# Three small moves in a hand-ordered pipeline: the softmax pieces, a copy of slots and a copy of values

## The chip, the cores and the metric

The kernel runs on one core of one Trainium2 chip. The metric is the device time of one execution in microseconds (us), read as the median of several runs. The profile is of one execution.

## The reference, cut to what matters

One layer of a transformer on 8 x 1024 tokens of 128 channels: `x + attention(norm(x)) + experts(norm(x))`. The attention is a windowed one with 64 positions, whose logits come out of two small networks on differences, and it is the part that the change touches:

```python
strain = disp_win - disp[:, :, :, None, :]                       # (B, 16 heads, T, 64, 16)
bond_act = gelu(strain @ W_strain + rel_emb @ W_pos)
bond_logits = (bond_act @ W_bond)[..., 0]
damage_act = gelu(strain @ W_dmg + b_dmg)
damage = sigmoid((damage_act @ W_dmg_out)[..., 0] + b_dmg_out[0])
logits = where(cmask, bond_logits - 10.0 * damage, -inf)
weights = softmax(logits, axis=-1)
out = einsum('bntd,bntde->bnte', weights, val_win)
```

The experts part routes each token to 8 of 160 small experts. Everything is float32.

## The kernel before, in words

A first stage norms the tokens and works out the routing, then come three phases: `attention(0)` for half of the tokens, `experts()`, and `attention(1)` for the other half. In `attention(0)` GpSimd also scatters the rows of tokens to the experts' slots, in `attention(1)` it gathers the experts' results back.

Each attention half is a loop over 16 steps `s` (numbered 0 to 15 and 16 to 31; a step is one chunk of 512 tokens and 8 of the 16 heads, so `par = s % 2` says which heads). A step has 16 items `n` (`NI = 16`), each a 128 x 4096 tile. For one item VectorE (DVE) or GpSimd (POOL, items 3, 7, 11 and 15, L954) makes the differences into a buffer, ScalarE (ACT) applies Gelu to it (L1021, L1023, in half 1 for items 6 and 14 L1017), and TensorE (PE) reduces it with eight matmuls into the logits in PSUM (L1190). DVE has one buffer for each of the three places in a group of four, so its item `n` waits until PE has finished item `n - 4`; GpSimd's two buffers let it run further ahead.

There is no scheduler. Each engine goes through `for n in range(NI)` in an order written out by hand, and semaphores join them. Work of earlier steps is placed at certain `n`, and a string of letters says which of it a step has. In step `s`:

- DVE, after its item: at n = 0, 4, 8, 12 it puts a group's logits into `lg` (L1111); at n = 6 it scales finished outputs (L1129, L1133); in half 1 it adds routed rows (L1064 to L1074) at n = 7 and n = 15; at n = 7, 8, 9, 10 it takes softmax piece j = 0 to 3 of the step before: it waits for `turned`, takes a maximum (L1120) and subtracts it (L1125), which counts `tokens_in` up.
- PE, after its item: at n = 4 to 7 it turns piece j = 0 to 3 into the one PSUM tile `ps_u` (L1230, L1236 for j = 0, L1238 for the others). Piece j may be turned only once DVE has read piece j - 1 (`tokens_in`). At n = 8 to 15 it turns eight pieces k = 0 to 7 of the `band` of the step before that into the same `ps_u` (L1253); k = 0 waits for all four pieces of the softmax (`tokens_in` at 4s). From n = 10 on it also multiplies with the values (L1158); the last two of these are done at n = 0 and 1 of the following step.
- ACT, after its item: at n = 9 it runs `bring`, a copy of 32 slot numbers per partition (L983), which GpSimd's `route` of the next step waits for; at n = 9 to 15 it copies the turned band k = 0 to 6 out of `ps_u` (L1037), k = 7 at n = 0 of the next step; at n = 12 it takes the exponential (L1029); at n = 1, 5, 9, 13 a Tanh (L1005), which waits for PE to have finished item n - 2.
- GpSimd, after each of its items: `route`, eight indirect DMAs (L933 in half 0, L942 in half 1); at n = 12 an addition of the output (L964); at n = 7 of even steps `spread`, which copies the values into `v_one` (L922) once PE has done the previous values, L1158 at n = 1 of the same step.

The softmax pieces on DVE and their partner on PE (half is written out in full below):

```python
if "s" in st and 7 <= n <= 10:                       # DVE
    j = n - 7
    dve.wait_ge(turned, 4 * (s - 1) + j + 1)
...
if some(4 * (s - 1) + j):                            # PE, at n = 4 + j
    pe.wait_ge(tokens_in, 4 * (s - 1) + j)
...
if some(4 * s if "s" in st else 0):                  # PE, at n = 8, ahead of band piece k = 0
    pe.wait_ge(tokens_in, 4 * s if "s" in st else 0)
```

Of the kernel before, what the change touches and what calls it, by code (L numbers as in the profile page):

```python
# [39 lines left out]
def moe_attention_layer(nc, x, w_dispT, w_val, relT, w_strain, w_pos, w_bond, w_dmg, b_dmg,  # L40
# [28 lines left out]
    with ExitStack() as ctx:  # L69
# [630 lines left out]
        def attention(half):  # L700
# [4 lines left out]
            first, end = half * NSTEP // 2, (half + 1) * NSTEP // 2  # L705
# [203 lines left out]
            def gpsimd(pool):  # L909
                if half == 0:  # L910
                    pool.memset(v_one[:], 1.0).then_inc(v_zeroed, 1)
                    pool.wait_ge(v_zeroed, 1)
                    pool.wait_ge(slots_zeroed, 16 * NCH)

                def spread(it):

                    pool.wait_ge(v_loaded, 16 * 2 * J * (it + 1))

                    if some(16 * it):
                        pool.wait_ge(av_done, 16 * it)  # L920
                        pool.sem_inc(held, 1)
                    pool.tensor_copy(v_one[:, :, :, 0:HS], v_raw[:].rearrange("p w (h e) -> p w h e", h=H))\  # L922
                        .then_inc(v_spread, 1)

                def route(s, par, j):

                    pool.wait_ge(slots_here, s + 1)
                    pool.sem_inc(held, 1)
                    if half == 0:
                        pool.wait_ge(rows_in, 16 * (s + 1))  # L930
                        pool.sem_inc(held, 1)
                        for i in range(j * TOPK, (j + 1) * TOPK):
                            pool.indirect_dma_start(  # L933
                                xslot_dram, bass.IndirectOffsetOnAxis(ap=slot_now[:, par, i:i + 1], axis=0),
                                xr[:, par, j, :], None).then_inc(scattered[par], 16)
                    else:

                        if some(s - first):
                            pool.wait_ge(sum_round, 2 * ROUND * (s - first - 1) + ROUND * (j // 2 + 1))
                            pool.sem_inc(held, 1)  # L940
                        for i in range(j * TOPK, (j + 1) * TOPK):
                            pool.indirect_dma_start(  # L942
                                yg[:, i, :], None, yslot_dram,
                                bass.IndirectOffsetOnAxis(ap=slot_now[:, par, i:i + 1], axis=0)).then_inc(gathered[j], 16)

                def step(s, it, par, st):
                    for n in range(NI):
                        cgrp, d0, ty = offsets(n)
                        if "i" in st and n % 4 in on_pool:
                            if pool_of[n] == 1:  # L950
                                pool.wait_ge(win_loaded[par], 32 * it + 32)
                            if some(NI * s + buffer_free(n)):
                                pool.wait_ge(item_done, NI * s + buffer_free(n))
                            pool.tensor_tensor(  # L954
                                item_buffer(n), windows(par, ty, d0, 8),
                                s_win[:, par, ty, PAD:PAD + TC].unsqueeze(1).to_broadcast([P, 8, TC]),
                                ALU.subtract).then_inc(sub_pool, 1)
                        if "y" in st and n == 12:

                            if some(it - 1):  # L960
                                pool.wait_ge(y_copied, it - 1)
                            if some(16 * (it - 1)):
                                pool.wait_ge(part_loaded, 16 * (it - 1))
                            pool.tensor_tensor(y_sb[:], y_sb[:], part_t[:], ALU.add).then_inc(y_ready, 1)  # L964
                        if "i" in st and n % 4 == 3:
                            route(s, par, n // 4)
                        if "a" in st and n == 7 and par == 0:
                            spread(it - 1)

                steps(pool, step)  # L970

            def scalar(act):
# [20 lines left out]
                def step(s, it, par, st):  # L993
                    for n in range(NI):
                        cgrp, d0, ty = offsets(n)
                        if "i" in st and n == 0 and isinstance(s, int) and s == first:
                            bring(s, it, par)
                        if half == 1 and "i" in st and n == 6:
                            gates(s, par)
                        if n % 4 == 1 and ("i" in st if n > 1 else "e" in st):  # L1000
                            k = 4 * s + cgrp - 1
                            act.wait_ge(item_done, 4 * k + 4)
                            if some(k - 1):
                                act.wait_ge(logits_in, k - 1)
                            act.activation(tanh_sb[:, (cgrp - 1) % 2], ps_d[:], ACT.Tanh,  # L1005
                                           bias=hbout[:], scale=0.5).then_inc(tanh_done, 1)
                        if "i" in st:
                            if n % 4 in on_pool:
                                if some(NPI * s + pool_of[n]):
                                    act.wait_ge(sub_pool, NPI * s + pool_of[n])  # L1010
                            else:
                                if some(ND * s + dve_of[n]):
                                    act.wait_ge(sub_dve, ND * s + dve_of[n])
                            u = item_buffer(n)
                            if n in biased:
                                for d in range(8):
                                    last = act.activation(u[:, d, :], u[:, d, :], ACT.Gelu,  # L1017
                                                          bias=rpos[:, d0 + d:d0 + d + 1])
                                last.then_inc(gelu_done, 1)
                            elif ty:  # L1020
                                act.activation(u, u, ACT.Gelu, bias=bdmg_sb[:]).then_inc(gelu_done, 1)  # L1021
                            else:
                                act.activation(u, u, ACT.Gelu).then_inc(gelu_done, 1)  # L1023

                        if n == 9 and "i" in st and (not isinstance(s, int) or s + 1 < end):
                            bring(s + 1, it + par, 1 - par)
                        if "s" in st and n == 12:
                            act.wait_ge(tokens_in, 4 * s)
                            act.activation(ml[:], ml[:], ACT.Exp).then_inc(exped, 1)  # L1029
                        for k, u in ((n - 9, s - 2) if n >= 9 and "a" in st else (0, None),  # L1030
                                     (7, s - 3) if n == 0 and "t" in st else (0, None)):
                            if u is not None:

                                act.wait_ge(band_turned, 8 * u + k + 1)
                                if some(8 * u + k - 1):
                                    act.wait_ge(av_done, 8 * u + k - 1)
                                act.activation(at_sb[:, k % 2].rearrange("p i t -> p (i t)"), ps_u[:], ACT.Copy)\  # L1037
                                    .then_inc(band_copied, 1)
                        if "y" in st and n == 2:
                            act.wait_ge(o_turned, it - 1)  # L1040
                            act.activation(oT_sb[:], ps_u[:], ACT.Copy).then_inc(o_copied, 1)
                        if "y" in st and n == 4:
                            if some(it - 1):
                                act.wait_ge(cproj_done, it - 1)
                            if some(16 * (it - 2)):
                                act.wait_ge(y_stored, 16 * (it - 2))
                            act.activation(y_sb[:].rearrange("p j c -> p (j c)"), ps_u[:], ACT.Copy)\
                                .then_inc(y_copied, 1)
# [3 lines left out]
            def vector(dve):  # L1052
# [24 lines left out]
                def step(s, it, par, st):  # L1077
                    for n in range(NI):
# [25 lines left out]
                        if n % 4 == 0 and ("i" in st if n > 4 else "e" in st):  # L1104
                            k = 4 * s + cgrp - 2
                            dve.wait_ge(tanh_done, k + 1)
                            if n > 4:

                                if some(4 * (s - 1)):
# [2 lines left out]
                                                     in0=tanh_sb[:, (cgrp - 2) % 2], scalar=-5.0,  # L1112
                                                     in1=ps_l[:, (cgrp - 2) % 2], op0=ALU.mult,
                                                     op1=ALU.add).then_inc(logits_in, 1)
                        if "s" in st and 7 <= n <= 10:

                            j = n - 7
                            dve.wait_ge(turned, 4 * (s - 1) + j + 1)
                            logit = ps_u[:].rearrange("p (d h) -> p d h", h=HH)
                            dve.tensor_reduce(mx[:, j, :], logit.rearrange("p d h -> p h d"), AX.X, ALU.max)\  # L1120
# [372 lines left out]
```

## Time and profile before

| | |
|---|---|
| Median of 3 runs | 3546.64 us (3544.49 to 3547.54) |
| The profiled execution's own time | 3547.54 us |
| Its span, first to last instruction | 3545.7 us |
| Mean granted TensorE clock | 0.866 |
| First attention half (with its start) | about 400 to 1600 us |
| Experts | about 1600 to 2110 us |
| Second attention half | about 2110 to 3530 us |

The sums of the prediction are made on the profiled execution. Its own time is 1.8 us above its span and 0.9 us above the median. In the views PE is TensorE's matmuls and PEld its weight loads, DVE is VectorE, ACT ScalarE, POOL GpSimd. A row of a timeline has the start in us, the length in us, the engine, the line, what it writes and reads, how many instructions are merged, and in brackets how long the engine had been idle just before and what ended that.

### The profile page before, as it was taken

The page shows a single profiled execution, that of the slowest core. Times are in us where ns is not written, and L with a number is a line of the kernel's source. Part 1 is how long each engine was busy: PE and PEld are TensorE (multiplying, and loading weights), DVE is VectorE, ACT ScalarE, POOL GpSimd, SP SyncE. Part 2 cuts the span into 40 slices and gives each one's busy share as a digit, 9 for nine tenths or more (in the row PEclk, how much of TensorE's full clock was granted, in tenths as well). Part 3 has the DMA queues.
Part 4 walks back from the last instruction along what each step waited for, and adds up shares of the span by engine and source line. Part 5 has one row for each costly group of instructions (what it writes and reads, how often), then busy time and mean ns, then how long its engine had stood idle before and what let it go on. Part 6 is the DMA issues. An engine that isn't in the chain of part 4 may idle for free.

```text
span 3545.7 us, 64286 instructions
## 1 busy us (share of the span) xinstructions
PE 2462.7 (69%) x21226; PEld 1194.3 (34%) x21226; DVE 2789.8 (79%) x4286; ACT 2505.1 (71%) x1717; POOL 2329.5 (66%) x1603
## 2 busy tenths in 40 slices
PE   4663567766677767677888886676777676767666
PEld 2441112222222222225667663222222222222224
DVE  6888998888898888873333447999989999999981
ACT  1110898988888888883333335989898988888982
POOL 1221888887888787863434346888787777777760
PEclk9896888888888889879999998888887888888985
DMA  6774122222222222227888883223232222223222
GB/s 246 286 291 149 41 72 83 81 91 82 99 84 81 77 85 85 87 75 223 243 245 243 243 245 107 84 82 94 81 108 77 87 75 85 80 85 90 81 83 75
DMA packets 366243, 435.33 MB, mean 123 GB/s; under 512 B 48673, under 2 KB 282993, under 8 KB 366066
## 3 DMA queue, kind: packets, MB, share of 16 engines
q1 hardware_dynamic: 284658, 278.53, 25.2%
q0 software_dynamic: 57216, 143.22, 12.3%
q10 hardware_dynamic: 24192, 11.02, 1.1%
q8 instruction: 136, 2.23, 0.3%
q14 instruction: 41, 0.34, 0.0%
HBM read 233.83 MB, written 198.77 MB: 122 GB/s over the span
## 4 chain that ended last, share of the span: by engine, by line
ACT 22%; DVE 20%; PE 16%; issue 15%; SPq 10%; DMA 2%; ACTq 0%; DVEq 0%; POOL 0%; POOLq 0%
PE ps L1190 11%; DVE u_dve L1098 8%; DVE u_dve L1093 7%; ACT u_dve L1023 7%; SPq L1297 5%; ACT u_pool L1021 5%; ACT u_dve L1021 4%; SPq L1298 3%; PE ps L1253 3%; SPq L1309 2%; ACT at_sb L1037 2%; DVE mx L1120 2%; DVE ps L1068 1%; ACT L1029 1%; DVE ml L1125 1%
## 5 line engine op out<-in xcount | busy, mean ns | idle before, releaser
L1098 DVE SCALAR_TENSOR_TENSOR u_dve<-s_win,rpos,ps_here 128x512 f32<-128x512 f32 x1792 | 1198.1, 742 | 161.3 <-PE ps L1190 112.4
L1190 PE MATMUL ps<-u_dve,wsel 128*32 128x512 f32 x6144 | 953.5, 749 | 404.4 <-ACT u_dve L1021 207.8
L954 POOL TENSOR_TENSOR u_pool<-s_win 128x4096 f32<-128x4096 f32 x128 | 1021.9, 7984 | 167.7 <-PE ps L1190 162.2
L1023 ACT ACTIVATE u_dve<-u_dve 128x4096 f32<-128x4096 f32 x224 | 810.1, 3616 | 57.4 <-DVE u_dve L1098 57.1
L1093 DVE TENSOR_TENSOR u_dve<-s_win,ps_here 128x4096 f32<-128x4096 f32 x160 | 703.8, 4416 | 62.9 <-PE ps L1190 62.9
L933 POOL DMA_INDIRECT xslot_dram<-xr,slot_now x512 | 497.4, 972 | 146.9 <-issue 145.4
L942 POOL DMA_INDIRECT yg<-yslot_dram,slot_now x512 | 485.7, 949 | 157.9 <-issue 147.0
L1021 ACT ACTIVATE u_dve<-u_dve,bdmg_sb 128x4096 f32<-128x4096 f32 x128 | 474.9, 3710 | 12.2 <-DVE u_dve L1093 11.7
L1021 ACT ACTIVATE u_pool<-u_pool,bdmg_sb 128x4096 f32<-128x4096 f32 x128 | 474.1, 3704 | 0.0
L1190 PEld LDWEIGHTS ps<-u_dve,wsel 128*32 128x32 f32 x6144 | 190.6, 125 | 816.0 <-issue 524.0
L1388 DVE TENSOR_TENSOR u_pool<-u_pool,ps 128x512 f32<-128x512 f32 x168 | 115.6, 688 | 338.3 <-ACT u_pool L1373 338.3
L1190 PE MATMUL ps<-u_pool,wsel 128*32 128x512 f32 x2048 | 279.2, 668 | 100.0 <-ACT u_pool L1021 100.0
L1037 ACT ACTIVATE at_sb<-ps 128x512 f32<-128x512 f32 x256 | 150.9, 590 | 240.6 <-PE ps L1253 177.0
L1366 ACT ACTIVATE u_pool<-ps_here 128x512 f32<-128x512 f32 x168 | 100.3, 597 | 280.7 <-PE ps_here L1320 280.7
L1253 PE MATMUL ps<-ident,band 128*128 128x128 f32 x1024 | 210.0, 337 | 123.4 <-issue 102.2
L1253 PEld LDWEIGHTS ps<-ident,band 128*128 128x128 f32 x1024 | 148.8, 199 | 387.6 <-issue 349.5
L1403 POOL DMA_DIRECT2D yslot_dram<-u_dve x168 | 128.5, 765 | 215.0 <-DVE u_dve L1394 185.3
L1238 PE MATMUL ps<-ident,lg 128*128 128x128 f32 x384 | 75.9, 330 | 182.0 <-DVE ml L1125 182.0
L1298 POOL DMA_DIRECT2D u_dve<-in_w_expert x168 | 90.4, 538 | 151.5 <-issue 105.8
L1158 PEld LDWEIGHTS ps<-v_one,at_sb 128*64 128x64 f32 x4096 | 156.3, 151 | 97.6 <-issue 77.3
L1346 PE MATMUL ps<-u_dve,u_pool 64*128 64x64 f32 x2688 | 187.1, 279 | 0.4 <-DVE u_pool L1388 0.4
L1333 PE MATMUL ps<-u_pool,u_dve 128*64 128x128 f32 x2688 | 186.5, 282 | 0.0
(144 smaller groups left out, 2929.2 us busy)
## 6 DMA issues: line engine op xcount, KB each, us to landing
band<-band_dram SPq DMA_DIRECT2D x32, 2048.0 KB
xslot_dram<-zero SPq DMA_DIRECT2D x16, 2688.0 KB, 9.1
u_dve<-xslot_dram SPq DMA_DIRECT2D x168, 256.0 KB, 3.5
yslot_dram<-u_dve POOLq DMA_DIRECT2D x168, 256.0 KB, 3.3
band_dram<-ml SPq DMA_DIRECT2D x64, 512.0 KB
u_dve<-in_w_expert SPq DMA_DIRECT2D x336, 64.0 KB, 2.8
s_win<-s_dram SPq DMA_DIRECT2D x64, 288.0 KB
s_dram<-s_sb POOLq DMA_DIRECT2D x16, 1024.0 KB, 4.7
```

The lines of the kernel that those rows point to most:

```text
L933: pool.indirect_dma_start(xslot_dram, bass.IndirectOffsetOnAxis(ap=slot_now[:, par, i:i + 1], axis=0), xr[:, par, j, :], None).then_inc(sc ...
L942: pool.indirect_dma_start(yg[:, i, :], None, yslot_dram, bass.IndirectOffsetOnAxis(ap=slot_now[:, par, i:i + 1], axis=0)).then_inc(gathere ...
L954: pool.tensor_tensor(item_buffer(n), windows(par, ty, d0, 8), s_win[:, par, ty, PAD:PAD + TC].unsqueeze(1).to_broadcast([P, 8, TC]), ALU.s ...
L1021: act.activation(u, u, ACT.Gelu, bias=bdmg_sb[:]).then_inc(gelu_done, 1)
L1023: act.activation(u, u, ACT.Gelu).then_inc(gelu_done, 1)
L1037: act.activation(at_sb[:, k % 2].rearrange("p i t -> p (i t)"), ps_u[:], ACT.Copy)\
L1093: last = dve.tensor_tensor(item_buffer(n), windows(par, ty, d0, 8), here.unsqueeze(1).to_broadcast([P, 8, TC]), ALU.subtract)
L1098: last = dve.scalar_tensor_tensor(out=item_buffer(n)[:, d, :], in0=s_win[:, par, ty, d0 + d + 1:d0 + d + 1 + TC], scalar=rpos[:, d0 + d:d0 ...
L1190: last = pe.matmul(logit[32 * g:32 * g + 32, :], wsel[:, ty, q, :], item_buffer(n)[:, d, :], start=(q == 0), stop=(q == 3))
L1253: last = pe.transpose(ps_u[:, i * P:(i + 1) * P], band[:, k // 2, 4 * (k % 2) + i:BANDW:HH], ident[:])
L1298: e.dma_start(we[:, u, i, :], w_expert[bass.ds(row, 1)].rearrange("e p f -> p (e f)"))\
L1346: last = pe.matmul(ps_z[:, u % 2, half, i * I:(i + 1) * I], hs[rows, u % 2, i * P:(i + 1) * P], we[rows, u, i, I:2 * I], start=True, stop= ...
```

## The change

Three places change, all of them in `attention`. On GpSimd `spread` stands ahead of the route of n = 7 and not behind it. On ACT `bring` stands at n = 13 and not at n = 9. On DVE the four softmax pieces stand at n = 8 to 11 and not at n = 7 to 10. PE's order is as it was.

```diff
@@ gpsimd
                                 ALU.subtract).then_inc(sub_pool, 1)
+                        if "a" in st and n == 7 and par == 0:
+                            spread(it - 1)
                         if "y" in st and n == 12:
...
                         if "i" in st and n % 4 == 3:
                             route(s, par, n // 4)
-                        if "a" in st and n == 7 and par == 0:
-                            spread(it - 1)
@@ scalar
-                        if n == 9 and "i" in st and (not isinstance(s, int) or s + 1 < end):
+                        if n == 13 and "i" in st and (not isinstance(s, int) or s + 1 < end):
                             bring(s + 1, it + par, 1 - par)
@@ vector
-                        if "s" in st and 7 <= n <= 10:
-
-                            j = n - 7
+                        if "s" in st and 8 <= n <= 11:
+
+                            j = n - 8
                             dve.wait_ge(turned, 4 * (s - 1) + j + 1)
```

## Rows read from the trace of the kernel before

**Rows 1.** The page, busy time of each engine over the span.

```profile
PE 2462.7 (69%) x21226; PEld 1194.3 (34%) x21226; DVE 2789.8 (79%) x4286; ACT 2505.1 (71%) x1717; POOL 2329.5 (66%) x1603
```

**Rows 2.** Critical chain in order of time, step 12: start, us, what.

```profile
1323.05 0.70 DVE ml L1125
1323.80 0.66 PE ps L1238 x4
1324.46 1.85 PE ps L1190 x16
1326.31 4.12 issue
1330.44 1.09 PE ps L1253 x4
```

**Rows 3.** Timeline of DVE, the same step 12.

```profile
1309.42 0.68 DVE L1120 TENSOR_REDUCE mx<-ps 128x8 f32<-128x512 f32 x1
...
1310.82 5.35 DVE L1098 SCALAR_TENSOR_TENSOR u_dve<-s_win,rpos,ps_here 128x512 f32<-128x512 f32 x8
1316.08 0.68 DVE L1111 SCALAR_TENSOR_TENSOR lg<-tanh_sb,ps 128x512 f32<-128x512 f32 x1
...
1318.01 4.41 DVE L1093 TENSOR_TENSOR u_dve<-s_win,ps_here 128x4096 f32<-128x4096 f32 x1
...
1323.66 5.34 DVE L1098 SCALAR_TENSOR_TENSOR u_dve<-s_win,rpos,ps_here 128x512 f32<-128x512 f32 x8
1328.93 0.68 DVE L1120 TENSOR_REDUCE mx<-ps 128x8 f32<-128x512 f32 x1
```

**Rows 4.** Timeline of ACT, steps 12 and 13.

```profile
1326.20 0.22 ACT L983 ACTIVATE slot_now<-slots_all 128x32 uint32 x1
1331.64 0.60 ACT L1037 ACTIVATE at_sb<-ps 128x512 f32<-128x512 f32 x1 [5.22 <-PE ps L1253]
...
1336.68 3.70 ACT L1021 ACTIVATE u_pool<-u_pool,bdmg_sb 128x4096 f32<-128x4096 f32 x1
...
1349.97 3.71 ACT L1021 ACTIVATE u_dve<-u_dve,bdmg_sb 128x4096 f32<-128x4096 f32 x1
```

**Rows 5.** Waits over the span: engine, line, releaser; us, times, longest.

```profile
ACT at_sb L1037 <- PE ps L1253: 177.0, 50, 16.5
```

**Rows 6.** Waits of DVE alone, the same columns.

```profile
DVE mx L1120 <- PE ps L1236: 16.0, 10, 3.3
```

**Rows 7.** Timeline of PE, step 24 (half 1, even): items 7 and 8.

```profile
2853.34 2.82 PE L1190 MATMUL ps<-u_pool,wsel 128*32 128x512 f32 x16
2857.95 0.66 PE L1238 MATMUL ps<-ident,lg 128*128 128x128 f32 x4 [1.79 <-DVE ml L1125]
2858.54 3.62 PE L1190 MATMUL ps<-u_dve,wsel 128*32 128x512 f32 x16
```

**Rows 8.** Timeline of PE, step 5 (half 0, odd): items 7 and 8.

```profile
761.00 1.92 PE L1190 MATMUL ps<-u_pool,wsel 128*32 128x512 f32 x16
766.07 0.99 PE L1238 MATMUL ps<-ident,lg 128*128 128x128 f32 x4 [3.14 <-DVE ml L1125]
766.99 3.22 PE L1190 MATMUL ps<-u_dve,wsel 128*32 128x512 f32 x16
```

**Rows 9.** Windows: stretch, us, then busy us (count) by engine, PEclk, DMA, GB/s.

```profile
1324.40:1326.30 1.90, 1.90 (x17) 0.40 (x16) 1.90 (x4) 1.90 (x2) 1.90 (x1) 1.00 0.11 26
2858.60:2862.10 3.50, 3.50 (x17) 0.53 (x16) 3.50 (x6) 2.04 (x2) 3.50 (x1) 0.51 0.24 66
```

**Rows 10.** Timeline of PE, step 12, item 1 and the values after it.

```profile
1298.42 0.76 PE L1158 MATMUL ps<-v_one,at_sb 128*64 128x9 f32 x16
```

**Rows 11.** Timeline of POOL, steps 12 and 13.

```profile
1284.71 8.17 POOL L954 TENSOR_TENSOR u_pool<-s_win 128x4096 f32<-128x4096 f32 x1 [5.44 <-PE ps L1190]
1293.04 0.99 POOL L933 DMA_INDIRECT xslot_dram<-xr,slot_now  x1 [0.16 <-issue]
...
1302.96 1.06 POOL L922 COPY v_one<-v_raw 128x1024 f32<-128x1024 f32 x1
1303.97 8.20 POOL L954 TENSOR_TENSOR u_pool<-s_win 128x4096 f32<-128x4096 f32 x1
...
1342.48 8.19 POOL L954 TENSOR_TENSOR u_pool<-s_win 128x4096 f32<-128x4096 f32 x1 [2.92 <-PE ps L1190]
1350.82 0.99 POOL L933 DMA_INDIRECT xslot_dram<-xr,slot_now  x1 [0.15 <-issue]
...
1364.74 8.22 POOL L954 TENSOR_TENSOR u_pool<-s_win 128x4096 f32<-128x4096 f32 x1 [4.08 <-PE ps L1190]
```

## The prediction, made before the change was run

> **What bounds the kernel now.** I read the page first, for the busy shares: DVE is the busiest engine with 79%, and none is full [rows 1]. So the order of the hand-written steps sets the time, and the chain of waits has to say which order. In step 12 it runs from DVE's softmax piece j = 2 to PE's turning of piece 3, through PE's item 8, then stands for 4.12 us in which PE has nothing to do, and goes on with band piece k = 0 [rows 2]. The timeline of DVE shows what these 4.12 us are: k = 0 waits for all four pieces (`tokens_in`), and DVE makes item 10 (from 1323.66) and piece 3 (from 1328.93, two operations that end at about 1330.33) meanwhile; k = 0 starts at 1330.44 [rows 2, 3]. The timeline of ACT shows who waits for k = 0: ACT stands 5.22 us before its copy of it [rows 4], and over the span it stands 177.0 us in 50 such waits, its longest item in the attention [rows 5]. Behind that copy ACT goes through Gelu 10 to 15 and Gelu 0 of the next step with little idle time, PE's item 0 follows Gelu 0, DVE's item 4 follows PE's item 0, and DVE is busy from its item 4 to piece 3. So a step is a ring: DVE from item 4 to piece 3, PE's k = 0, ACT from the copy of k = 0 to Gelu 0. What delays k = 0 delays the whole step.
>
> **The softmax pieces, n = 7..10 to 8..11.** On DVE the order was j0, item 8, L1111, j1, item 9, j2, item 10, j3, item 12. It becomes item 8, L1111, j0, item 9, j1, item 10, j2, j3, item 12. DVE's work up to the end of j2 is now what it was up to the start of j3, since only the order differs: item 10 has moved ahead of j2. In step 12 that is the time from 1309.42 to 1328.93, 19.5 us [rows 3]. I looked for new waits inside it. DVE's item 8 needs PE's item 4, which is done before j0 is turned; item 9 needs item 5, done before j1 is turned. Item 10 needs PE's item 6, which follows the turning of j1, at most 1.1 + 3.6 = 4.7 us behind j0, while DVE has item 9 and j1 to do, 5.7 us (1318.01 to 1323.66 holds one item and one piece) [rows 3, 7]. So nothing inside it waits.
>
> Behind j2 the ring differs. Before, j2 was followed by item 10 and j3 on DVE, with PE's turning of piece 3 and item 8 under their cover. Now j2 is followed at once by j3, which waits for the turning of piece 3, and PE does piece 3, item 8 and only then k = 0, since its order is as it was. What was hidden under item 10 lies open: turning and item 8 took 1326.31 - 1323.75 = 2.56 us [rows 2]. So k = 0 starts at 1328.93 + 2.56 = 1331.49 instead of 1330.44, **+1.05 us**. DVE's own j3 (1.4 us) ends earlier than item 8 and is covered.
>
> That is with the array at its higher clock: this item 8 ran at a granted 1.00, which is 2.4 GHz, and took 1.9 us; that of step 24 ran at 0.51, close to 1.2 GHz, and took 3.62 us [rows 7, 9]. With a slow turning (about 1.1) and a slow item the sum is 4.8 us and k = 0 comes at 1333.7, **+3.25 us**. Which one? PE waits longer ahead of item 8 now: between j1 and j2 DVE has item 10 and a piece, 6.6 us, and PE in it a turning and item 7, 2.5 us fast or 4.7 slow, so 4 or 2 us idle. The nearest row for the first is step 5, where PE was idle for 3.14 us, then took 0.99 and 3.22 [rows 8]: 4.15 us, so +2.7. For the second it is step 12 (fast) or step 24 (slow, after 1.79 us idle) [rows 2, 7]. I take +2.7 in two of three steps and +1.05 in the third, 2.15 on average. The steps with a band are 2 to 31, 30 of them: **+64.5 us** (bounds 31 and 98).
>
> After step 24's wait of 1.79 us the granted clock was half, after step 12's it was full. The Trainium skill (TensorE: Matmul & The Clock Gate, What's actually happening) has the array at half speed by default and lets recent activity raise it. By that rule more waiting speaks for the upper bound; the trace agrees in that the 3.14 us wait led to a slow item.
>
> Two things go the other way. DVE stood 16.0 us in 10 waits ahead of j0 for the turning of piece 0 (L1236) [rows 6]; item 8 now stands there instead and needs no turning. I take **-14 us**, for part of the longest waits is PE's item 4, which item 8 waits for too. And k = 0 took 1.09 us after PE's 4.12 us of idleness [rows 2]; right behind an item it may run at the higher clock. I take 0.15 us a step, **-5 us** (0 to -12). If ACT's Gelu 8 comes 1.4 us earlier it helps nothing, since ACT then stands longer before k = 0.
>
> What is late besides: PE's item 6 and 7, by up to 5 us. ACT's Tanh and Gelu 9 wait for item 7. Piece 1 ends 6.7 us ahead of piece 2; PE's turning and item 7 take at most 4.7 of that, Gelu 9 another 3.7 [rows 4] and the Tanh under 1, which together end less than 3 us behind piece 2, before PE's k = 0 is done. GpSimd's item 15 waits for item 7 as well, and its Gelu comes over 20 us later. SP's loads of the mask and the values wait for piece 3 to be turned; they are used in the next steps. All at nothing; without that cover it is the 5 us.
>
> **bring, n = 9 to 13.** At n = 9 its 0.22 us lay in ACT's 5.22 us of waiting [rows 4]; at n = 13 it lies in the busy stretch of ACT. Between 0 and 0.22 us a step, and it starts while the one before it drains: I take 0.1, **+3 us** (0 to 7). The slot numbers come to GpSimd later: its route behind item 3 started at 1350.82, and Gelu 13 ended at 1353.68 [rows 4, 11], so it waits 3 us more, with its eight DMAs behind it. Then item 7, which before waited 4.08 us for PE [rows 11], absorbs it. Cost nothing; without the cover 3 us a step.
>
> **spread ahead of the route.** It needs PE's values of n = 1, which end at 1299.2 [rows 10], while GpSimd's item 7 ends at 1292.9. So GpSimd stands 6.3 us ahead of spread, where before it issued routes. Spread to 1300.3, eight DMAs in 10 us (1293.04 to 1302.96), item 11 at 1310.4 instead of 1303.97: 6.4 us late [rows 11]. Queued behind it are item 11, two routes, item 15 and item 3 of the next step. ACT takes item 11 at 1336.68 [rows 4], and item 11 is now done at 1318.6: 18 us of slack. The delay is then used up in GpSimd's waits for PE, 2.92 and 4.08 us [rows 11]. In half 1 DVE takes the gathered rows tens of us later. Nothing is gained: PE takes the values at n = 10. Cost nothing; if the cover were gone, 6.4 us in each of 15 even steps.
>
> Sum: 3547.5 + 64.5 - 14 - 5 + 3 = **3596 us**, against a median of 3546.6: slower by 1.4%.
>
> **The rivals.**
> (a) The clock stays high at piece 3 and item 8 in all steps: 30 x 1.05 = 31, then 3547.5 + 31 - 14 - 5 + 3 = 3562. For it: item 8 of step 12 was fast [rows 2, 9]. Against: the new waits are longer, and 3.14 us made a slow item [rows 8].
> (b) Faster: k = 0 does not set the step, DVE's queue does. Then the wait ahead of j0 is saved and nothing lies open: 3547.5 - 14 + 3, 3536. It decides from the point where turning and item 8 take less than the 1.4 us of j3 that they replace; the fastest seen is 2.56 [rows 2], so this needs slack behind k = 0 that ACT's 5.22 us of waiting denies.
> (c) No change: the three moves leave every engine's busy time alone, DVE's 2789.8 us too [rows 1], and where DVE had no wait the order is worth nothing: about 3547. Against it is the ring above, in which DVE's new wait ahead of item 12 for PE's item 8 appears. The Trainium skill's rule (Perfetto Trace Analysis, Identifying the Most-Contended Engine) is to look to the engine with the highest occupancy, which here is not touched.
> (d) GpSimd becomes the limit in the even steps: its late item 11, 6.4 us and a 3 us later route, reach Gelu 11. 15 x 3 = 45 us on top, 3641. It decides from a delay of 18 us, which two moves of 6.4 and 3 do not reach.
>
> **The numbers.** Forecast 0.74, (a) 0.14, (b) 0.05, (c) 0.03, (d) 0.04. All slow in all steps gives 3547.5 + 98 - 14 + 3 = 3634; (a) is 3562. The range is 3562 to 3634. A measurement of this kernel can tell about 0.2% from no change, 7 us. Faster 0.05, same 0.03, slower 0.92.
>
> **What would show it.** Right: DVE has a wait ahead of j3 for L1238 (about 0.8 us, 30 times) and one ahead of item 12 for PE L1190; PE's k = 0 follows item 8 without idle time; ACT's waits for L1253 grow from 177.0 us; the wait for L1236 is gone; GpSimd has a wait of 6 us ahead of L922 that nobody pays for. The chain's 4.12 us of "issue" ahead of k = 0 has gone and DVE's item 10 stands ahead of j2. Wrong: if ACT's waits for L1253 do not grow, or if item 10 waits for item 6, or Gelu 11 for GpSimd.

## The result, and the profile after

| | before | after |
|---|---|---|
| Median | 3545.56 us (3541.84 to 3547.54, 4 runs) | 3606.26 us (3599.3 to 3616.2, 4 runs) |
| Profiled execution, its own time | 3547.54 us | 3600.81 us |
| Its span | 3545.7 us | 3599.0 us |
| Mean granted TensorE clock | 0.866 | 0.854 |

The ratio is 1.0172 with a 95% interval of 1.0149 to 1.0195: slower by 1.7%. The profiled execution was forecast at 3596 us and took 3600.8.

The page of the changed kernel, busy times: next to [rows 1] PE and its weight loads have 7 to 8 us more each and DVE 5 us more, ACT and GpSimd no more than before, while the span is 53.3 us longer. Most of the time went into waiting.

```profile
PE 2469.6 (69%) x21226; PEld 1202.1 (33%) x21226; DVE 2795.2 (78%) x4286; ACT 2502.1 (70%) x1717; POOL 2328.4 (65%) x1603
```

The chain of the changed kernel in step 12, the answer to [rows 2]. Item 10 (5.34 us) stands ahead of piece 2 now, the 4.12 us without work ahead of k = 0 are gone, and instead the turning of piece 3, item 8 and k = 0 stand one behind the other on PE.

```profile
1337.28 5.34 DVE u_dve L1098 x8
1342.63 0.61 DVE mx L1120
...
1343.26 0.70 DVE ml L1125
...
1344.01 1.11 PE ps L1238 x4
1345.12 2.96 PE ps L1190 x16
1348.09 0.66 PE ps L1253 x4
```

The timeline of DVE in the same step, the answer to [rows 3]. Piece 2 ends at 1343.95; then DVE stands 1.20 us for the turning of piece 3 and 1.59 us ahead of item 12 for PE's item 8. Neither wait was there before.

```profile
1324.37 5.35 DVE L1098 SCALAR_TENSOR_TENSOR u_dve<-s_win,rpos,ps_here 128x512 f32<-128x512 f32 x8
...
1342.55 0.68 DVE L1120 TENSOR_REDUCE mx<-ps 128x8 f32<-128x512 f32 x1
1343.26 0.69 DVE L1125 TENSOR_TENSOR ml<-ps,mx 128x512 f32<-128x512 f32 x1
1345.16 0.69 DVE L1120 TENSOR_REDUCE mx<-ps 128x8 f32<-128x512 f32 x1 [1.20 <-PE ps L1238]
1345.89 0.69 DVE L1125 TENSOR_TENSOR ml<-ps,mx 128x512 f32<-128x512 f32 x1
1348.17 5.36 DVE L1098 SCALAR_TENSOR_TENSOR u_dve<-s_win,rpos,ps_here 128x512 f32<-128x512 f32 x8 [1.59 <-PE ps L1190]
```

The timeline of PE, step 12 of the changed kernel, from item 5 to item 9. After 7.59 us of waiting item 6 takes 3.64 us; after 4.08 us item 8 takes 3.03 us; item 9 behind it takes 1.92.

```profile
1331.77 1.12 PE L1238 MATMUL ps<-ident,lg 128*128 128x128 f32 x4 [7.59 <-DVE ml L1125]
1332.81 3.64 PE L1190 MATMUL ps<-u_dve,wsel 128*32 128x512 f32 x16
1337.42 0.66 PE L1238 MATMUL ps<-ident,lg 128*128 128x128 f32 x4 [0.97 <-DVE ml L1125]
1338.01 1.92 PE L1190 MATMUL ps<-u_pool,wsel 128*32 128x512 f32 x16
1344.01 1.11 PE L1238 MATMUL ps<-ident,lg 128*128 128x128 f32 x4 [4.08 <-DVE ml L1125]
1345.05 3.03 PE L1190 MATMUL ps<-u_dve,wsel 128*32 128x512 f32 x16
1348.02 0.71 PE L1253 MATMUL ps<-ident,band 128*128 128x128 f32 x4
1348.66 1.92 PE L1190 MATMUL ps<-u_dve,wsel 128*32 128x512 f32 x16
```

For comparison, item 9 of the same step in the kernel before, on PE, and ACT's copy of k = 1, which waited for the piece that PE turned behind it:

```profile
1331.46 3.64 PE L1190 MATMUL ps<-u_dve,wsel 128*32 128x512 f32 x16
```

```profile
1336.18 0.60 ACT L1037 ACTIVATE at_sb<-ps 128x512 f32<-128x512 f32 x1 [0.43 <-PE ps L1253]
```

The timeline of ACT, the answer to [rows 4]: where one wait of 5.22 us was, there are two, 5.51 us ahead of the Tanh (for item 7) and 4.56 us ahead of the copy of k = 0.

```profile
1340.00 0.69 ACT L1005 ACTIVATE tanh_sb<-ps,hbout 128x512 f32<-128x512 f32 x1 [5.51 <-PE ps L1190]
1340.58 3.70 ACT L1021 ACTIVATE u_dve<-u_dve,bdmg_sb 128x4096 f32<-128x4096 f32 x1
1348.84 0.60 ACT L1037 ACTIVATE at_sb<-ps 128x512 f32<-128x512 f32 x1 [4.56 <-PE ps L1253]
```

Waits over the span in the changed kernel (engine, line, releaser; us, times, longest). ACT's waits for the turned band (L1253, nearly all of them for k = 0) were 177.0 us [rows 5] and those of the Tanh 43.6 us: 221 us together, now 299. DVE's wait for L1236 [rows 6] is not in the list any more.

```profile
ACT tanh_sb L1005 <- PE ps L1190: 161.6, 35, 8.2
ACT at_sb L1037 <- PE ps L1253: 137.2, 34, 16.5
```

```profile
DVE u_dve L1098 <- PE ps L1190: 170.6, 76, 6.9
...
DVE mx L1120 <- PE ps L1238: 36.9, 34, 1.2
```

The same view of the kernel before:

```profile
POOL u_pool L954 <- PE ps L1190: 162.2, 56, 5.6
...
DVE u_dve L1098 <- PE ps L1190: 112.4, 43, 8.1
...
ACT at_sb L1037 <- PE ps L1158: 63.3, 51, 2.8
...
ACT tanh_sb L1005 <- PE ps L1190: 43.6, 24, 3.1
```

GpSimd's waits in the changed kernel: it stands for the slots (53.2 us at L942 and 34.3 more at L933) and for the values as forecast, and its waits for PE ahead of its items went from 162.2 us to 77.6.

```profile
POOL u_pool L954 <- PE ps L1190: 77.6, 68, 4.5
...
POOL v_one L922 <- PE ps L1158: 53.4, 10, 6.5
POOL yg L942 <- ACT slot_now L983: 53.2, 13, 4.1
```

**Where the 53.3 us are.** I cut every step in two, from the start of DVE's item 4 to the start of k = 0, and from there to DVE's item 4 of the next step, and took the differences of the two traces. The first part is longer by 70.4 us in 29 steps (2 to 31 without 16, which begins a half): 0.8 to 3.3 us each, 2.8 on average in half 1. The second part is shorter by 23.7 us in 28. Up to item 4 of step 2 there are 5.3 us, at the joint of the halves 3.1, at the end -1.7. Together these are the 53.3 us, but for rounding.

The first part splits once more at the point up to which DVE has the same work in both kernels, the start of piece 3 before and the end of piece 2 now. Up to there the changed kernel is 8.1 us shorter in the 29 steps. From there to k = 0 it takes 4.22 us on average (3.9 to 4.7) and not 1.51: 78.5 us longer, 2.71 a step.

### The profile page after: what moved, and what is told of

Read it like the earlier page. It is cut to its first block, busy times and chain, and to the rows that moved or that the text cites. A ratio compares the mean times of both kernels' runs of the same rounds, so it can differ in the third digit from the quotient of the medians.

```text
span 3599.0 us, 64286 instructions
## 1 busy us (share of the span) xinstructions
PE 2469.6 (69%) x21226; PEld 1202.1 (33%) x21226; DVE 2795.2 (78%) x4286; ACT 2502.1 (70%) x1717; POOL 2328.4 (65%) x1603
## 4 chain that ended last, share of the span: by engine, by line
DVE 26%; ACT 22%; issue 14%; PE 13%; SPq 10%; DMA 2%; ACTq 0%; DVEq 0%; POOLq 0%; POOL 0%
DVE u_dve L1098 12%; PE ps L1190 9%; DVE u_dve L1093 8%; ACT u_dve L1023 7%; SPq L1297 4%; ACT u_dve L1021 4%; ACT u_pool L1021 4%; SPq L1298 3%; ACT at_sb L1037 2%; SPq L1309 2%; ACT u_dve L1017 2%; DVE mx L1120 2%; PE ps L1253 2%; DVE ps L1068 1%; DVE ml L1125 1%
## 5 line engine op out<-in xcount | busy, mean ns | idle before, releaser
L1098 DVE SCALAR_TENSOR_TENSOR u_dve<-s_win,rpos,ps_here 128x512 f32<-128x512 f32 x1792 | 1198.2, 741 | 219.7 <-PE ps L1190 170.6
L954 POOL TENSOR_TENSOR u_pool<-s_win 128x4096 f32<-128x4096 f32 x128 | 1021.4, 7980 | 83.9 <-PE ps L1190 77.6
L942 POOL DMA_INDIRECT yg<-yslot_dram,slot_now x512 | 486.2, 950 | 201.7 <-issue 145.5
L933 POOL DMA_INDIRECT xslot_dram<-xr,slot_now x512 | 495.4, 967 | 179.2 <-issue 144.2
L1238 PE MATMUL ps<-ident,lg 128*128 128x128 f32 x384 | 93.7, 389 | 334.1 <-DVE ml L1125 334.1
L1037 ACT ACTIVATE at_sb<-ps 128x512 f32<-128x512 f32 x256 | 150.8, 589 | 187.8 <-PE ps L1253 137.2
L1253 PEld LDWEIGHTS ps<-ident,band 128*128 128x128 f32 x1024 | 144.5, 198 | 262.3 <-issue 231.2
L1253 PE MATMUL ps<-ident,band 128*128 128x128 f32 x1024 | 200.2, 324 | 17.7 <-ACT at_sb L1037 14.6
L1238 PEld LDWEIGHTS ps<-ident,lg 128*128 128x128 f32 x384 | 59.4, 191 | 444.6 <-DVE ml L1125 444.6
L1005 ACT ACTIVATE tanh_sb<-ps,hbout 128x512 f32<-128x512 f32 x128 | 87.7, 685 | 161.6 <-PE ps L1190 161.6
L1158 PEld LDWEIGHTS ps<-v_one,at_sb 128*64 128x64 f32 x4096 | 155.9, 151 | 104.8 <-issue 85.3
```

What stands on the lines that cost most here:

```text
L933: pool.indirect_dma_start(xslot_dram, bass.IndirectOffsetOnAxis(ap=slot_now[:, par, i:i + 1], axis=0), xr[:, par, j, :], None).then_inc(sc ...
L942: pool.indirect_dma_start(yg[:, i, :], None, yslot_dram, bass.IndirectOffsetOnAxis(ap=slot_now[:, par, i:i + 1], axis=0)).then_inc(gathere ...
L954: pool.tensor_tensor(item_buffer(n), windows(par, ty, d0, 8), s_win[:, par, ty, PAD:PAD + TC].unsqueeze(1).to_broadcast([P, 8, TC]), ALU.s ...
L1098: last = dve.scalar_tensor_tensor(out=item_buffer(n)[:, d, :], in0=s_win[:, par, ty, d0 + d + 1:d0 + d + 1 + TC], scalar=rpos[:, d0 + d:d0 ...
L1158: last = pe.matmul(ps_o[tokens, j, h, :], at_sb[:, k % 2, i, tokens], v_one[:, 2 * j + half, h0 + h, :], start=True, stop=True)
L1253: last = pe.transpose(ps_u[:, i * P:(i + 1) * P], band[:, k // 2, 4 * (k % 2) + i:BANDW:HH], ident[:])
```

## The experiments

All ratios are to the kernel before, which ran between them on the same chip (median 3544 to 3546 us).

**The softmax move alone.** The third hunk of the change on the kernel before.

```diff
-                        if "s" in st and 7 <= n <= 10:
-                            j = n - 7
+                        if "s" in st and 8 <= n <= 11:
+                            j = n - 8
```

> The kernel before with one of the three moves: the softmax pieces on DVE at n = 8 to 11. Ring theory: this move is the whole change, so the time is that of the changed kernel within 0.3%, about 3603 us (3593 to 3613), and DVE's wait ahead of item 12 for PE's item 8 is there in nearly all steps. Rival: the copy of slots at n = 13 and spread ahead of the route take a share through GpSimd's new waits (53 us for slot_now, 53 us ahead of L922 in the changed kernel); then this kernel is well below it, about 3575 us.

Measured 3610.7 us (3599.85 to 3611.58), ratio 1.0175 (1.0159 to 1.0191): the whole loss. Item 4 to k = 0 is longer by 72.4 us in its profile, as against 70.4. The rival is out.

**The other two moves alone.** The changed kernel with the softmax pieces back at n = 7 to 10.

```diff
-                        if "s" in st and 8 <= n <= 11:
-                            j = n - 8
+                        if "s" in st and 7 <= n <= 10:
+                            j = n - 7
```

> The kernel before with the other two moves: bring at n = 13 and spread ahead of the route; the softmax pieces stay at n = 7 to 10. Ring theory: within 0.2% of the kernel before, 3546 to 3551 us, with GpSimd's new waits of about 50 us each for the slots and ahead of L922 taken out of its waits for PE ahead of L954. Rival: GpSimd's delay of 6 us in even steps reaches ACT, and this kernel is at 3565 us or more.

Measured 3550.08 us (3547.45 to 3554.76), ratio 1.0018 (1.0009 to 1.0027). GpSimd's new waits were there and were paid out of its waits for PE, which fell from 162.2 to 59.3 us; ACT never stands for GpSimd:

```profile
POOL u_pool L954 <- PE ps L1190: 59.3, 49, 3.0
...
POOL yg L942 <- ACT slot_now L983: 53.1, 13, 4.1
...
POOL v_one L922 <- PE ps L1158: 42.4, 9, 7.0
```

**Each of the two by itself.** bring at n = 13 on the kernel before:

```diff
-                        if n == 9 and "i" in st and (not isinstance(s, int) or s + 1 < end):
+                        if n == 13 and "i" in st and (not isinstance(s, int) or s + 1 < end):
```

> The kernel before with bring alone at n = 13. The two moves without the softmax gave 1.0018 of before (1.0009 to 1.0027). If that is bring's 0.1 to 0.2 us in ACT's busy stretch, this one gives the same, 1.001 to 1.002; if it is spread, this one is 1.000.

Measured 3546.77 us (3540.89 to 3552.86), ratio 1.0004 (0.9995 to 1.0014). And spread ahead of the route on the kernel before:

```diff
+                        if "a" in st and n == 7 and par == 0:
+                            spread(it - 1)
...
                             route(s, par, n // 4)
-                        if "a" in st and n == 7 and par == 0:
-                            spread(it - 1)
```

> The kernel before with spread alone ahead of the route. bring and spread together gave 1.0018, bring alone 1.0004 (0.9995 to 1.0014). If spread costs what is left, this one is 1.0010 to 1.0020; if the two only add up to noise, it is 1.000.

Measured 3546.27 us (3540.65 to 3552.24), ratio 1.0004 (0.9994 to 1.0013). Neither shows by itself. Together they gave 1.0018; whether that is their sum or a third thing these intervals don't say.

**PE follows.** The changed kernel with PE's turning moved by one item too.

```diff
-                        if "s" in st and 4 <= n <= 7:
-                            j = n - 4
+                        if "s" in st and 5 <= n <= 8:
+                            j = n - 5
```

> The changed kernel with PE's turning of the softmax pieces moved by one item too, from n = 4 to 7 to n = 5 to 8. Item 8 then stands before the turning of piece 3, and k = 0 waits for piece 3 on DVE. Ring theory: behind the end of j2 come the turning (0.7 to 1.1 us) and j3 (1.4 us), 1 us a step more than before and not 3; less the waits ahead of j0 and what a quicker k = 0 gives, 3530 to 3565 us. Rival: what costs is that DVE takes its pieces one item later at all, whatever PE does; then it stays at 3600 us.

Measured 3578.59 us (3573.58 to 3582.16), ratio 1.0090 (1.0074 to 1.0105). About 28 us of the 61 come back, and item 4 to k = 0 is longer by 33.3 us and not 70.4, 1.1 us a step in half 1 and not 2.8. So item 8 between piece 3 and k = 0 is about half of what the first part lost; what is left, 1.1 us a step, is about the turning of piece 3 (0.94 us on average), which still lies open. But the time lies above the 3565 us that I gave: the second part of the step is only 1.5 us shorter in all and not 23.7. PE has again a wait ahead of k = 0, and item 9 takes 3.45 us on average and not 1.94 as in the changed kernel.

**k = 0 ahead of item 8.** The changed kernel, PE (`turn_band` is the old code for one band piece, put into a function):

```diff
                         cgrp, d0, ty = offsets(n)
+                        if "a" in st and n == 8:
+                            turn_band(s, it, st, 0)
...
-                            if k == 0:
...
+                            if k > 0:
+                                turn_band(s, it, st, k)
```

> The changed kernel with PE's turning of band piece k = 0 placed ahead of item 8's matmuls instead of behind them. Ring theory: k = 0 then waits for piece 3 alone (turning and 1.4 us) and ACT copies it about 2 us earlier a step, but DVE's item 12 waits for an item 8 that comes later by k = 0 and the wait, about 3 us more. If the ring runs through k = 0 and ACT, 3550 to 3580 us; if DVE's item 12 takes over as what is late, 3600 us or more. Rival (item 8 in between is not what costs, but PE's slow turning and matmuls as such): no change from the changed kernel, 3600 us.

Measured 3600.37 us (3598.55 to 3604.81), ratio 1.0158 (1.0142 to 1.0173): what ACT gains DVE loses. The rival, too, expected 3600 us, so the time alone doesn't decide; the waits do. DVE's waits ahead of L1098 for PE's items (112.4 us before, 170.6 in the changed kernel) grew again, and in the timelines those ahead of item 12 alone went from 0 to 58.0 to 137.4, which the rival doesn't explain:

```profile
DVE u_dve L1098 <- PE ps L1207: 198.1, 65, 6.5
```

Item 4 to k = 0 became 46.5 us shorter than in the changed kernel, and the second part 40.2 us longer. So the step has two branches behind piece 3, k = 0 to ACT and item 8 to DVE's item 12. In the changed kernel the one through k = 0 ends later, for DVE still waits 96.5 us ahead of its items 4; the other is not much behind it.

**The clock.** The changed kernel with idle transposes in PE's waits:

```diff
+                def fill(count):
+                    for _ in range(count):
+                        pe.transpose(ps_2[:, 1, 288:288 + P], ident[:], ident[:])
...
+                            if "i" in st:
+                                fill((0, 0, 5, 10)[j])
                             if some(4 * (s - 1) + j):
                                 pe.wait_ge(tokens_in, 4 * (s - 1) + j)
```

> The changed kernel with PE kept busy in its new waits: 5 idle transposes (into an unused part of PSUM) ahead of its wait for softmax piece 1, 10 ahead of that for piece 2, about 0.2 us each at the high clock. If the low clock of piece 3's turning and item 8 is what makes a step 3 us longer and not 1, item 8 goes from 2.9 to 3.6 us down to 1.9 in most steps, and 1.7 us x 30 = 50 us come back: 3545 to 3570 us. Rival: the clock does not follow, or the transposes stand in the way of the turning; then 3600 us or more.

Measured 3584.01 us (3581.6 to 3596.89), ratio 1.0125 (1.0106 to 1.0143). That is above the 3545 to 3570 us expected. Item 8 was fast (1.92 us) in 8 of 29 steps, where the changed kernel has none and the kernel before 19; its mean went from 3.32 to 2.92 us, 0.40 x 29 = 12 us, and item 4 to k = 0 became 14.4 us shorter, of the 18 us between the profiled spans (3599.0 to 3580.9). The direction holds, the size was overrated, since most items 8 stayed slow. From the windows view (the granted clock is the last but two): item 8 of step 12 in the changed kernel ran at a granted 0.59, most of it at 1.2 GHz.

```profile
1344.90:1347.90 3.00, 3.00 (x18) 0.59 (x16) 1.38 (x2) 0.00 (x0) 3.00 (x1) 0.59 0.20 51
```

**The same filling in the kernel before**, 12 transposes ahead of the wait for k = 0 and 12 ahead of that for Gelu 13:

```diff
+                            if n == 13:
+                                fill(12)
                             pe.wait_ge(gelu_done, NI * s + n + 1)
...
                             if k == 0:
+                                if "i" in st:
+                                    fill(12)
```

> The kernel before with 12 idle transposes ahead of PE's wait for band piece k = 0 (4.1 us long) and 12 ahead of its wait for Gelu 13 (4.3 us). If the clock after these waits costs time in the ring, k = 0 takes 0.7 instead of 1.1 us and items 9 and 13 take 1.9 instead of 3.6, of which ACT's waits of k = 1 and of k = 5 give back 0.3 to 1 us a step: 3510 to 3535 us. Rival: item 9 and 13 are covered by ACT's Gelu, and nothing moves: 3540 to 3550 us.

Measured 3509.73 us (3504.01 to 3522.01), ratio 0.9909 (0.9888 to 0.9930): faster than both kernels. The mean granted clock rose from 0.866 to 0.901; item 9 took 2.2 us on average and not 3.5, item 13 2.7 and not 3.4. Its two halves, each alone:

> The kernel before with the 12 idle transposes ahead of the wait for k = 0 alone. It splits e6's gain of 36 us. k = 0 takes 0.7 and not 1.1 us and item 9 1.9 instead of 3.6, which saves ACT's 0.3 us wait at k = 1: 0.4 to 0.8 us a step, 3520 to 3535 us. Rival: all of e6 comes from item 13; then 3545 us.

Measured 3545.02 us (3536.61 to 3553.32), ratio 1.0001 (0.9989 to 1.0013): nothing, and not the 3520 to 3535 us expected, though k = 0 took 0.70 us on average and not 0.96 and the mean granted clock was 0.882. In its trace the gain of 0.5 us a step at Gelu 11 was there, and 0.7 at the end of Gelu 0 of the next step; but PE's item 0 took 2.93 us on average and not 2.38, and at DVE's item 4 0.2 us was left.

> The kernel before with the 12 idle transposes ahead of the wait for Gelu 13 alone, the other part of e6. ACT's waits for the values of L1158 (63 us in 51 waits) shrink by 15 to 20 us: 3525 to 3535 us. Rival: nothing of e6 comes from here, 3545 us.

Measured 3520.58 us (3507.4 to 3528.09), ratio 0.9937 (0.9918 to 0.9955). This is somewhat below the 3525 to 3535 us expected. ACT's waits for the values (L1158) went from 63.3 us to 38.8:

```profile
ACT at_sb L1037 <- PE ps L1158: 38.8, 24, 2.8
```

Most of the gain is that of item 13, where PE's item, band piece and values stand in the chain between Gelu 13 and ACT's copy of k = 5. Both fillings together gave 0.3% more, but the two intervals overlap; whether filling k = 0 adds anything is open.

**The opposite move.** The kernel before with piece 3 on DVE ahead of item 10.

```diff
-                        if "s" in st and 7 <= n <= 10:
-                            j = n - 7
+                        for j in ((), (0,), (1,), (2, 3))[max(0, n - 6)] if "s" in st and n <= 9 else ():
```

> The kernel before with the last softmax piece on DVE ahead of item 10 and not behind it (pieces at n = 7, 8, 9, 9): the opposite move. Ring theory: DVE waits 0.8 to 1.2 us for the turning of piece 3, k = 0 starts 2 to 4 us earlier, ACT's Gelu 10 then waits for DVE's item 10 instead, which is 7.6 to 8 us behind piece 2 and not 8.4 as Gelu 10 was: 0.4 to 0.8 us a step, 3525 to 3540 us. Rival: DVE's own queue sets the step, and its new wait of 1 us costs 30 us: 3565 to 3580 us.

Measured 3550.85 us (3544.04 to 3556.52), ratio 1.0019 (1.0009 to 1.0029): both missed. k = 0 came 3.5 us a step earlier (item 4 to k = 0 shorter by 102.3 us), and the second part was longer by 98.0: Gelu 10 waited 3.05 us a step for DVE's item 10, and the copy of k = 2 waited 1.10 us behind an item 10 on PE that took 3.53 us on average and not 1.94. In its timeline of ACT, step 12, the copy of k = 0 waits 0.52 us and Gelu 10 then 3.54 for DVE's item 10:

```profile
1325.46 0.60 ACT L1037 ACTIVATE at_sb<-ps 128x512 f32<-128x512 f32 x1 [0.52 <-PE ps L1251]
1329.60 3.62 ACT L1023 ACTIVATE u_dve<-u_dve 128x4096 f32<-128x4096 f32 x1 [3.54 <-DVE u_dve L1098]
1333.12 0.58 ACT L1037 ACTIVATE at_sb<-ps 128x512 f32<-128x512 f32 x1
1333.60 3.70 ACT L1021 ACTIVATE u_pool<-u_pool,bdmg_sb 128x4096 f32<-128x4096 f32 x1
1338.15 0.60 ACT L1037 ACTIVATE at_sb<-ps 128x512 f32<-128x512 f32 x1 [0.85 <-PE ps L1156]
```

**That order, with filling** ahead of Gelu 10 and 13:

```diff
+                            if n in (10, 13):
+                                fill(12)
                             pe.wait_ge(gelu_done, NI * s + n + 1)
```

> The kernel before with softmax piece 3 ahead of item 10 (as in e7) and 12 idle transposes on PE ahead of its waits for Gelu 10 and for Gelu 13. In e7 the 0.9 us that Gelu 10 came earlier was given back at ACT's copy of k = 2, which stood 0.9 us for values behind a slow item 10. If so, item 10 is fast here, the wait at k = 2 goes, and the kernel is below the filled kernel e6: 3480 to 3505 us. Rival: the order of e7 has no gain to keep; 3510 us or more.

Measured 3510.03 us (3509.08 to 3510.35), ratio 0.9900 (0.9886 to 0.9915), the same as the filled kernel of the order before, which was filled at k = 0 and 13, and not the 3480 to 3505 us expected: item 10 still took 2.84 us and the copy of k = 2 waited 0.62 us. Moving the last softmax piece ahead of item 10 gains nothing here, with filling or without.

## Why the prediction was right, and where its steps were not

- **The ring through k = 0, and its mechanism: right for a delay, and shown.** The softmax move alone gives the whole loss, the chain and DVE's two new waits are the forecast ones, no new wait came up from item 4 to piece 2 (19.7 us of waits there before, 8.6 now), and moving PE along brings back a good part. But it holds one way only. When k = 0 came 3.5 us earlier, DVE's item 10 took over as what is late and nothing was gained; of that branch the prediction says nothing but in its rival (b).
- **Item 8 and the turning, 2.15 us a step, 64.5 us: too small.** It was 2.71 us a step, the 2.7 that I had worked out for a slow item 8 from [rows 8], in all steps and not in two of three: item 8 took 2.88 to 3.64 us in each of the 29. The fast row that I leaned on for the third [rows 2] was the usual case before. The length of PE's last wait, by which I chose, doesn't decide it alone. It came as forecast (2.3 to 4.1 us ahead of the turning of piece 3), but in the kernel before item 8 took 1.92 us after 2.65 us of waiting (step 25) and 3.64 after 1.98 (step 15). With the 14 us of the waits ahead of j0 taken off, the first part of the step was forecast at +50.5 us and was +70.4. The Trainium skill (TensorE: Matmul & The Clock Gate, What's actually happening) lets recent activity raise the clock; the trace agrees, the steps have more waiting ahead of item 8 (3.1 us on average ahead of the turning of piece 3, before 2.1), its granted clock in step 12 was 0.59, and filling the waits brought 8 of 29 back.
- **The waits ahead of j0, -14 us: right in kind, too large.** L1236 has gone from the waits, and the odd steps of half 0, most of which had them, grew by 0.8 to 2.2 us, while even ones grew by 2.1 to 3.2. But DVE's way up to piece 2 became only 8.1 us shorter.
- **A quicker k = 0, -5 us: too small.** The second part of the step gave back 23.7 us, 0.86 a step. In step 12 k = 0 takes 0.71 us and not 1.09, item 9 behind it 1.92 and not 3.64, and ACT's copy of k = 1 no longer waits (0.43 us before). At the higher clock what follows is quicker too, which I had put at nothing. That is 0.46 us a step at Gelu 11; the other 0.4 comes later, most of it ahead of Gelu 15, where ACT's wait for k = 5 fell from 0.80 to 0.49 us on average, and its cause is open. The first part was forecast 19.9 us too low, the second 18.7 us too high, and they cancel; 3596 came so near by luck.
- **bring +3 us, spread nothing.** Each alone measured 0.04% (1.4 us) above nothing, and the intervals, up to 0.14% (5 us), tell neither from nothing nor bring from 3 us; GpSimd's waits were absorbed as forecast.
- **One check was wrong.** ACT's waits for L1253 did not grow, they fell from 177.0 to 137.2 us. I had written that the Tanh's delay costs nothing, which holds in step 12 (Gelu 9 is over at 1344.28 and k = 0 begins at 1348.02), but it takes over part of the same wait: Tanh and k = 0 together grew by 78 us. The sum of the waits in a stretch was the thing to name.
- **Step 1**, which has no band, was left out and cost with the start 5.3 us, 4.3 of them between its item 4 and that of step 2.
- **The rivals.** That the busiest engine decides (Perfetto Trace Analysis in the Trainium skill, Identifying the Most-Contended Engine): DVE's busy time changed by 0.2% and the time by 1.7%, so here the rule would mislead; the trace has the time in waits on all three engines. A high clock in all steps, no cost at all, and GpSimd as the limit were each refuted above. That k = 0 has no say is refuted for the delay; when it came earlier, DVE's queue did set the step.

## What to carry to other kernels

In a pipeline ordered by hand, write down for the one late transfer who works under its cover: moving a short wait behind a long item costs nothing on its own engine, but what the other engine had done meanwhile now follows it. Moving the partner along brought back about half of the loss here, and leaving both where they were was best. Ask it both ways: a late transfer made earlier may only uncover the next one. Check a forecast of waits by their sum along a stretch, since a wait moves from one line to the next, and see whether PE's short jobs in the chain come right after a wait: keeping PE busy at two such places gave 0.9%, more than any order tried, and at one of them alone nothing.

## What the runs showed of the hardware

Idle transposes that compute nothing made the kernel before 0.9% faster (3509.7 us). The mean granted clock rose from 0.866 to 0.901, and the items behind the filled waits were quicker (item 9 3.5 to 2.2 us, item 13 3.4 to 2.7). The same filling of the wait ahead of k = 0 alone raised the clock to 0.882 and the speed of k = 0 and item 9, but not that of the kernel (3545.0 us). How long PE's last wait was didn't tell the speed of what followed: in the changed kernel item 8 took 3.16 us after 2.53 us in step 5 and 3.03 after 4.08 in step 12, and in the kernel before 1.92 after 2.65 us in step 25.
